# Output bias ahead of the gathers, four banks for the last output tiles, the first row fill in another slot, and the multiply with the reciprocals on VectorE

**Profiler page.** One profiled execution on the slowest core, in us unless ns is written; L12 is line 12 of the kernel. 1 busy time (PEld: TensorE's weight loads), 2 busy tenths in 40 slices (PEclk: granted clock), 3 DMA queues, 4 the chain that ended last, 5 costly groups with the idle time before them and its releaser, 6 DMA issues.

```text
span 5000.1 us, 66240 instructions
## 1 busy us (share of the span) xinstructions
PE 4638.2 (93%) x24484; PEld 1873.6 (37%) x24484; DVE 3055.2 (61%) x7970; ACT 2305.5 (46%) x3011; POOL 1061.3 (21%) x991
## 2 busy tenths in 40 slices
PE   7999999989998999999899988899989999999999
PEld 2333333333332333433444433334333333333333
DVE  6777776557677777666466675555524455454554
ACT  4455554466654444444444555444443333333332
POOL 0112221111111111111111111111113333333333
PEclk9999999999999999999999999999999999999999
DMA  1111111121111110011111211111120000000000
GB/s 60 35 59 49 46 41 42 39 88 58 64 62 46 38 37 33 31 35 51 63 61 61 70 59 52 35 37 35 45 71 22 13 1 13 13 13 13 1 13 9
DMA packets 164465, 201.67 MB, mean 40 GB/s; under 512 B 36273, under 2 KB 119601, under 8 KB 162866
## 3 DMA queue, kind: packets, MB, share of 16 engines
q1 hardware_dynamic: 141106, 176.34, 10.5%
q0 software_dynamic: 23040, 21.10, 1.7%
HBM read 128.86 MB, written 68.42 MB: 39 GB/s over the span
## 4 chain that ended last, share of the span: by engine, by line
PE 60%; issue 19%; DVE 13%; ACT 4%; DMA 2%; POOL 1%; SPq 0%; DVEq 0%; POOLq 0%; ACTq 0%
PE psO L722 8%; PE small L651 7%; PE small L658 6%; PE psT L697 6%; PE psT L927 5%; PE psS L679 4%; DVE nmb L1172 4%; PE psT L780 3%; PE psT L651 2%; PE psT L887 2%; PE psO L942 2%; PE psT L897 2%; PE psT L942 2%; ACT probs L992 2%; DVE nmb L1169 2%
## 5 line engine op out<-in xcount | busy, mean ns | idle before, releaser
L992 ACT ACTIVATE probs<-psT 128x1024 f32<-128x1024 f32 (+3 forms) x1280 | 1160.0, 961 | 1269.6 <-PE psT L697 1076.9
L1172 DVE TENSOR_REDUCE nmb<-psS 128x1 bf16<-128x512 f32 x1024 | 649.7, 685 | 282.5 <-PE psS L679 282.4
L1169 DVE CUSTOM_DVE_ANT_0 out<-psS,pens_sb 128x512 f32<-128x512 f32 x1024 | 665.2, 685 | 236.7 <-issue 235.5
L697 PE MATMUL psT<-low 32*128 32x512 f32 (+3 forms) x5120 | 748.1, 605 | 25.4 <-ACT probs L992 22.3
L679 PE MATMUL psS<-out 32*128 32x512 bf16 (+3 forms) x2560 | 597.0, 377 | 119.6 <-DVE nmb L1169 58.0
L722 PE MATMUL psO<-probs,V 128*32 128x512 f32 (+3 forms) x5120 | 655.3, 584 | 18.0 <-DVE probs L1181 11.8
L1355 DVE TENSOR_REDUCE parts<-psS 128x2 bf16<-128x1024 f32 x256 | 314.9, 1230 | 531.3 <-PE psS L914 531.3
L1098 ACT ACTIVATE probs<-psT 128x1024 f32<-128x1024 f32 x256 | 262.0, 1023 | 524.9 <-PE psT L930 524.9
L679 PEld LDWEIGHTS psS<-out 32*128 32x128 bf16 x2560 | 149.9, 91 | 816.5 <-issue 439.7
L780 PE MATMUL psT<-out,W 128*128 128x512 f32 x768 | 383.0, 621 | 0.4
L1022 ACT ACTIVATE low<-small,vec 128x256 f32<-128x256 f32 (+1 forms) x464 | 261.9, 616 | 230.4 <-PE small L651 230.2
(11 more groups left out here) (178 smaller groups left out, 5770.4 us busy)
## 6 DMA issues: line engine op xcount, KB each, us to landing
o_mid<-out SPq DMA_DIRECT2D x160, 256.0 KB, 2.0
oN<-o_mid POOLq DMA_DIRECT2D x160, 128.0 KB, 3.5
oN<-r_mid SPq DMA_DIRECT2D x80, 256.0 KB
x_mid<-xe SPq DMA_DIRECT2D x40, 512.0 KB, 2.9
xw<-x_mid SPq DMA_DIRECT2D x36, 512.0 KB, 4.0
xe<-x_mid SPq DMA_DIRECT2D x36, 512.0 KB, 4.9
cT<-ctxT SPq DMA_DIRECT2D x20, 512.0 KB, 5.6
W<-wm SPq DMA_DIRECT2D x6, 1024.0 KB, 8.5
```

What stands on the lines that cost most here:

```text
L697: last = nc.tensor.matmul(psT[j][:, q0:S], Kf[rows_of(j), q, a, c, kt * P:(kt + 1) * P], Qf[rows_of(j), q, a, c, q0:S], start=True, stop=p ...
L992: nc.scalar.activation(probs[:, i % 2, two, q0:S], psT_all[:, two, q0:S], ACT.Exp, scale=float(DH) ** -0.5)\
L1169: nc.vector.tensor_tensor_reduce(junk[:, e, 0:n], psS[e][:, 0:n], penalty, 1.0, -3.0e38, ALU.add, ALU.max, at).then_inc(sem[f"s_read{e}"], 1)
L1172: nc.vector.tensor_reduce(at, psS[e][:, 0:n], AX, ALU.max).then_inc(sem[f"s_read{e}"], 1)
```

**Timings so far.**

- median of 3 runs: 5001.2 us (4998.02 to 5005.82)
- the profiled execution: its time, its span: 5001.92 us, 5000.1 us
- PE, DVE, ACT, POOL busy: 93%, 61%, 46%, 21%
- five stages / tail, by the timeline: up to about 3750 us / from about 3790 us
- GpSimd multiply with the reciprocals (L1454): 40 times, 2337/2354/3416 ns min/median/max
- GpSimd bias addition of one tile (L1430): 256 times, 711/728/1702 ns
- VectorE normalisation of one tile of xw (L1149): 160 times, 400/602/2596 ns
- the same of one tile of xe: 96 times, 402/408/416 ns

**Computes.**

```python
q = (layer_norm(x) @ q_w).reshape(B, N, 16, 16)
k, v = ...                                      # from the context, or from x
attn = softmax(where(mask, neg, q k^T * scale))
out = (attn @ v).reshape(B, N, 256)
x = x + out @ proj_w + proj_b
# three of the five:
x = x + gelu(layer_norm(x) @ fc1_w + fc1_b) @ fc2_w + fc2_b
```

**Patch.** GpSimd adds the bias row at the start of a turn, ahead of the reciprocal square root and the gathers. The multiply `oC * rB` moves to VectorE, in slot 9 of a turn with an MLP and slot 12 of one without. The fill `m0` of `nxt` moves from slot 24 to 25 (with an MLP) or from 26 to 24. The four output tiles of the last batch element get a bank each; seven of the eight products of each are issued before the wait for the last scaling, and each tile is stored by itself.

```diff
@@ -76,8 +76,8 @@
 Y_USES = {True: uses_at("10 y01, 12 y23"), False: uses_at("14 y0, 15 y1, 17 y2, 19 y3")}
 MLP_USES = uses_at("18 h0, 19 h1")
 CTX_USES = {True: uses_at("13 c0, 14 c1"), False: uses_at("10 c0 c1")}
-NXT_USES = {True: uses_at("6 x0, 7 x1, 9 q0, 16 k0, 21 q1, 23 k1, 24 m0, 27 v0, 29 v1"),
-            False: uses_at("6 x0, 7 x1, 9 q00, 10 q01, 11 k00, 13 k01, 21 q10, 23 q11, 25 k10, 26 m0, 27 k11, 29 v0, 31 v1")}
+NXT_USES = {True: uses_at("6 x0, 7 x1, 9 q0, 16 k0, 21 q1, 23 k1, 25 m0, 27 v0, 29 v1"),
+            False: uses_at("6 x0, 7 x1, 9 q00, 10 q01, 11 k00, 13 k01, 21 q10, 23 q11, 24 m0, 25 k10, 27 k11, 29 v0, 31 v1")}
 COUNT_USES = uses_at("30 w")
 MASKS_AT = (3, 5, 7)
 
@@ -100,6 +100,7 @@
 C_STATS, C_NORMALISE = {True: (8, 9), False: (6, 7)}, {True: (11, 12), False: (9, 10)}
 MLP_STATS, MLP_NORMALISE = (13, 14), (16, 17)
 RECIP_AT = 5
+SCALE_AT = {True: 9, False: 12}
 
 
 class Unit:
@@ -178,7 +179,7 @@
 TAIL_MIXED = len(TAIL_FIRST) - 1
 TAIL_EARLY = TAIL_MIXED - 3
 TAIL_TURNS = {5: TAIL_FIRST[:TAIL_EARLY], 7: TAIL_FIRST[TAIL_EARLY:TAIL_MIXED]}
-TAIL_END = [f"s{PAIRS - 1}"] + [f"y{B - 1}_{t}" for t in range(T)]
+TAIL_END = [f"s{PAIRS - 1}"]
 TAIL = TAIL_FIRST + [name for at in range(PAIRS * T) for name in tail_extras(*divmod(at, T))] + TAIL_END
 TAIL_AT = {name: i for i, name in enumerate(TAIL)}
 assert len(TAIL_AT) == len(TAIL)
@@ -329,6 +330,8 @@
         tail_summed = semaphore("tail_summed")
         tail_o_scaled = semaphore("tail_o_scaled")
         out_stored = semaphore("out_stored")
+        last_full = semaphore("last_full")
+        last_read = semaphore("last_read")
 
         def count(name, u, k):
 
@@ -485,6 +488,7 @@
         psO5 = [psO[:], psT[2]]
         tail_small = [small[:], psT[3]]
         tail_mixed = [psS[0], psT[3]]
+        last_banks = [tail_small[(TAIL_AT[TAIL_END[0]] + 1) % 2], psS[0], psS[1], psT[0]]
 
         block = stack.enter_context(nc.Block())
 
@@ -633,10 +637,10 @@
                 name = f"y{b - 1}_{T - 1}"
                 sp.wait_ge(tail_small_read[tail_bank(name)], tail_fills(name) + 2)
                 sp.dma_start(tokens(out[b - 1]), x5[(b - 1) % 2][:]).then_inc(out_stored, 16)
-            name = f"y{B - 1}_{T - 1}"
-            sp.wait_ge(tail_small_read[tail_bank(name)], tail_fills(name) + 2)
-            sp.dma_start(tokens(out[B - 1]), x5[(B - 1) % 2][:]).then_inc(out_stored, 16)
-            sp.wait_ge(out_stored, 16 * B)
+            for t in range(T):
+                sp.wait_ge(last_read, t + 1)
+                sp.dma_start(out[B - 1, t * P:(t + 1) * P, :], x5[(B - 1) % 2][:, t, :]).then_inc(out_stored, 16)
+            sp.wait_ge(out_stored, 16 * (B - 1 + T))
 
 
         @block.tensor
@@ -975,8 +979,24 @@
                             pe.wait_ge(tail_small_read[tail_bank(name)], tail_fills(name) + 2)
                     tail_outputs(at - 1)
             tail_outputs(T * PAIRS - 1)
-            for name in TAIL_END:
-                tail_fill(name)
+            tail_fill(TAIL_END[0])
+
+            def last_tile(t, pairs):
+                for m in pairs:
+                    last = nc.tensor.matmul(last_banks[t][:, 0:D], o5[(B - 1) % 2][m][:, t * P:(t + 1) * P], Wo5[:, m, :],
+                                            start=m == 0, stop=m == NP - 1)
+                return last
+
+            name = TAIL[-2]
+            pe.wait_ge(tail_small_read[tail_bank(name)], tail_fills(name) + 2)
+            pe.wait_ge(tail_s_read, T * PAIRS)
+            pe.wait_ge(tail_exp_done, T * PAIRS)
+            pe.wait_ge(tail_o_scaled, PAIRS - 1)
+            for t in range(T):
+                last_tile(t, range(NP - 1))
+            pe.wait_ge(tail_o_scaled, PAIRS)
+            for t in range(T):
+                last_tile(t, range(NP - 1, NP)).then_inc(last_full, 1)
 
 
         @block.scalar
@@ -1232,6 +1252,12 @@
                 dve.wait_ge(sem["recip"], count("recip", u, 1))
                 nc.vector.tensor_tensor(rsum[:, 0, :], rsum[:, 1, :], valid64[:], ALU.mult).then_inc(sem["recip"], 1)
 
+            def scale(u):
+
+                dve.wait_ge(sem["o_in"], count("o_in", u, 64))
+                dve.wait_ge(sem["recip_in"], count("recip_in", u, 32))
+                nc.vector.tensor_tensor(oC, oC, rB, ALU.mult).then_inc(sem["o_scaled"], 1)
+
             def take_hidden(place, u, k):
 
                 src = (psT[2], small[:])[k]
@@ -1249,6 +1275,8 @@
                 mlp = place.body.mlp
                 if prev is not None and slot == RECIP_AT:
                     reciprocals(prev)
+                if prev is not None and slot == SCALE_AT[mlp]:
+                    scale(prev)
                 if nxt is not None:
                     if slot in X_STATS:
                         if slot == X_STATS[0]:
@@ -1405,8 +1433,11 @@
                     tail_moments_of(b + 1)
                 if m == 4 and kt == 2 and b + 1 < B:
                     tail_normalise(b + 1)
-            for name in TAIL_END:
-                tail_take(name)
+            tail_take(TAIL_END[0])
+            for t in range(T):
+                dve.wait_ge(last_full, t + 1)
+                xs = x5[(B - 1) % 2][:, t, :]
+                nc.vector.tensor_tensor(xs, xs, last_banks[t][:, 0:D], ALU.add).then_inc(last_read, 1)
 
 
         @block.gpsimd
@@ -1447,23 +1478,15 @@
                         g = 2 * c + a
                         nc.gpsimd.dma_start(oC[DL * a:DL * (a + 1), c, :], strips[g, :, 0:DH, :]).then_inc(sem["o_in"], 16)
 
-            def scale(u):
-
-                pool.wait_ge(sem["o_in"], count("o_in", u, 64))
-                pool.wait_ge(sem["recip_in"], count("recip_in", u, 32))
-                nc.gpsimd.tensor_tensor(oC, oC, rB, ALU.mult).then_inc(sem["o_scaled"], 1)
-
             def body(place, prev, cur, nxt):
+                if prev is not None:
+                    pool.wait_ge(sem["xe_in"], count("xe_in", prev, 16))
+                    pool.wait_ge(wo_in, 16 * (prev.s + 1))
+                    bias_x(o_row).then_inc(sem["biased"], 1)
                 if nxt is not None:
                     rsqrt(nxt, 1)
                 if prev is not None:
                     gather_outputs(place, prev)
-                if prev is not None:
-                    pool.wait_ge(sem["xe_in"], count("xe_in", prev, 16))
-                    pool.wait_ge(wo_in, 16 * (prev.s + 1))
-                    bias_x(o_row).then_inc(sem["biased"], 1)
-                if prev is not None:
-                    scale(prev)
                 if nxt is not None and nxt.s == 0:
                     rsqrt(nxt, 2)
                 if nxt is not None:
```

**After the run.** Run time went down by 1.5%.

| | before | after |
|---|---|---|
| median | 5003.5 us (4 runs, 4998.0 to 5017.5) | 4931.2 us (4 runs, 4920.7 to 4939.1) |
| ratio | | 0.985 (95% interval 0.9822 to 0.9878) |
| span of the profiled execution | 5000.1 us | 4918.8 us |
| PE, DVE, ACT, POOL busy, us | 4638, 3055, 2306, 1061 | 4592, 3029, 2305, 968 |

The kernel became 1.5% faster, 72 us by the medians, four times the 18 us that were forecast and outside the range.

The account below looks back on a forecast made before the run. TensorE was taken to bound the kernel, in step with VectorE through only two banks of maxima ahead. The terms 20 + 15 - 23 + 6 = 18 us gave 4983 us, with a range of 4962 to 4999.

Parts of the forecast that it names:

- I count a third as exposed: 20 us back: GpSimd's bias additions overlapping VectorE's xw normalisation: of some 59 us of VectorE time lost, a third reaches TensorE, 20 us back.
- 15 us back: TensorE's 14 waits on the multiply, 32.9 us, shrink by about 1.1 us each on VectorE: 15 us back.
- 23 us lost: VectorE gains 51 us of multiply work, in order; a bit under half should reach TensorE: 23 us lost.
- The forecast slower ending: VectorE, blocked on the reciprocals' load, withholds maxima in every unit; all 51 us reach TensorE: about 5026 us; slower 0.10.
- The end: Last four tiles: seven eighths of their products run during the last sums, reciprocal and scaling; final store smaller: 6 us back.
- The fill: The moved row fill of the next unit was priced at nothing.

**Why the prediction was wrong.**

The main cause: GpSimd's four bias additions overlapped VectorE's normalisation of the next unit. With the bias addition moved to the front alone, the old kernel took 4945 us against 5011, ratio 0.987, where the whole change gave 0.985.

**The bias.** The prediction saw this overlap, and its size on VectorE: some 59 us too much, and 117.8 us became 59.2. What failed is the term behind it, "I count a third as exposed: 20 us back", which put nothing down for the clock or for the order of VectorE's work. It measured 65 us (54 to 77 by the interval), about all of VectorE's lost time and not a third. Nor was the share even. Seven turns of each stage were compared. With the bias first alone, those of the first three stages became 10 us shorter in sum and those of the last two 42 us, yet VectorE had lost about as much to the overlap in either group (26 and 29 us, by the means of the normalisation). A share of the overlap's length was the wrong measure, as the stall has three prices:
- the stall itself: in the fourth stage two tiles took 3.16 us in place of 0.73, and TensorE stood 2.45 us;
- the clock: behind the stall the granted clock was 0.74, 0.50 and 0.62 in three stretches of 3 us, an estimated 3.4 us more. Over seven turns of the fourth stage TensorE's products took 410.7 us before and 394.9 after, for the same work. The old kernel's trace held this, but the page's digit of 9 for every slice hid a mean clock of 0.985 (0.991 after). The runs show it too: (1 - granted clock) x span is 90 us in the median of 13 runs of the old kernel and 59 us in that of four with the bias first, a difference of 31 us beside the 65;
- the order: the reciprocals stand behind the normalisation in VectorE's order, so in the fifth stage the store, the spread and the output projection came later too. TensorE waited 4.12 us in one turn, and 20.1 us in seven; with the bias first alone it was 5.0 us in seven, and these turns became 17 us shorter, with hardly a difference in the clock.

That the overlap is the cause, and not GpSimd's order, is shown by a run and by a turn: with the bias addition left late but held until the normalisation was done, the old kernel took 4948 us (ratio 0.988); and with the bias put back in the changed kernel (4987 us, ratio 0.9955), the one turn of the fourth stage in which the bias started 0.3 us after the normalisation took 58.9 us beside 64.5 and 66.7. The Trainium skill (SBUF — State Buffer, "Who interferes with whom") has a rule for it: a `tensor_scalar` of VectorE in a two-port mode and GpSimd exclude each other, and whichever issues first has the shared ports for its whole instruction. The traces agree with the exclusion: one tile of the float32 normalisation took 2.4 us in place of 0.4 beside GpSimd's additions. Which mode it ran in no run shows, and on who comes first the trace differs, as said below.

**The multiply.** The prediction had 15 us back from TensorE's shorter waits and 23 us lost to VectorE's added work, 8 us slower in sum. With the multiply put back on GpSimd the changed kernel took 4927 us (ratio 0.9831 against 0.985; the intervals overlap). So the forecast sum is neither borne out nor refuted. The 15 us were too many: 13 of the 32.9 us of TensorE's wait were the bias's doing (with the bias first alone it was 19.7 us), and the move of the multiply took it from 19.9 to 9.5, 10 us. The 23 us were to be lost through withheld maxima, and TensorE's waits on them read the same with the multiply on either engine (48.6 and 48.4 us on the larger group), though VectorE did stand waiting for the spread reciprocals as forecast, 59.8 us, 25 times. The forecast slower ending, in which all of VectorE's new work reaches TensorE, did not come.

**The end.** 6 us forecast; 24.9 became 18.0 us between the last sum and the end, 6.9 us, and 24.7 with the end put back. The size was right, and so were its parts: some 5 us of products were to be hidden and 4.1 were, and from the last addition to the end of the span, where the store runs, it is 2.4 us in place of 3.3.

**The fill**, priced at nothing: with it put back the ratio was 0.9851 against 0.985. Right, within 0.3%. It moved VectorE's waits by 104 us, so a long row of waits need not cost time on an engine that is not the limit.

**What stays open.** The intervals are 0.2 to 0.3% to either side, 9 to 14 us. The bias alone (0.987) and the changed kernel with the multiply put back (0.9831) lie 0.4% apart, of which the end explains 0.14%; whether the rest is the fill, something of both, or scatter was not settled. With the bias put back in the changed kernel 23 us of the gain stayed, where the bias first alone leaves only 10 of 75 us to the rest; these intervals hold that difference too. Nor was the clock tested by itself: its price is an estimate from the granted clock, not from a run that holds it up.

**What to carry to other kernels.**

Where a GpSimd operation may run beside a float32 tensor-scalar of VectorE, look at the minimum, median and maximum of that VectorE instruction: 400/602/2596 ns for one shape pointed at the cause. For a stall of TensorE look at three prices: the stall, the half-clock stretch read behind it, and what stands behind the stalled instruction in its engine's order. Do not take their sum for the gain: 5.9 us for one stall and its clock stood against 3.9 us gained per turn. The cure need not be less work: moving one operation away from the other engine's, or holding it back by one wait, gave 1.3 and 1.2%.

**What the runs showed of the hardware.**

- VectorE did not get its turn between GpSimd's instructions. The bias addition is four instructions of about 0.7 us, from 2538.17 us on in the kernel before. Of the two normalisation tiles from 2537.98 us on the first took 2433 ns, to 2540.41 us, so it stood through three of the four; the second took 806 ns. The first by itself:

```profile
L1149 DVE TENSOR_SCALAR xn<-xw,mom,rstd x1: 2433/2433/2433, 2538.0 to 2538.0; 128x256 f32<-128x256 f32 x1
```

- By the times on record VectorE's tile was there first, 0.2 us ahead of GpSimd's first addition, and it was still the one that stood. Whether the recorded start is the moment at which it had its operands is not shown.
- GpSimd's additions beside VectorE's row maxima, which read from PSUM, showed no such thing: in the changed kernel two of them, at 2491.88 and 2492.50 us, took 0.69 us each beside the additions of 2490.55 to 2493.32 us, and the average is 685 ns in both kernels.
